# A state-space layer whose scan goes in chunks of 64 tokens instead of 128

**Trace summary.** One profiled execution on the slowest core, in us unless ns is written; L12 is line 12 of the kernel. 1 busy time (PEld: TensorE's weight loads), 2 busy tenths in 40 slices (PEclk: granted clock), 3 DMA queues, 4 the chain that ended last, 5 costly groups with the idle time before them and its releaser, 6 DMA issues.

```text
span 309.5 us, 6427 instructions; the slowest of 8 cores (305.6 to 309.5 us)
## 1 busy us (share of the span) xinstructions
PE 277.7 (90%) x2429; PEld 172.2 (56%) x2429; DVE 220.6 (71%) x460; ACT 208.9 (67%) x391; POOL 161.8 (52%) x187
## 2 busy tenths in 40 slices
PE   0688808899779999999999999999999999999995
PEld 0545805464245554554444444788776666466884
DVE  2569987786983455699798774788896397975453
ACT  1429755369999969979778663877996689971000
POOL 2346820059989742898908766568654630640300
PEclk9999965999999999999999999999999999999999
DMA  7999080000400003002130015031111010000001
GB/s 171 300 342 306 13 270 20 0 2 2 136 1 2 0 7 133 0 3 71 58 137 0 1 29 177 3 104 36 36 36 30 11 36 2 0 0 0 2 0 69
DMA packets 9118, 19.69 MB, mean 64 GB/s; under 512 B 1136, under 2 KB 5888, under 8 KB 8448
## 3 DMA queue, kind: packets, MB, share of 16 engines
q1 hardware_dynamic: 9088, 19.29, 19.8%
HBM read 18.23 MB, written 1.05 MB: 62 GB/s over the span
## 4 chain that ended last, share of the span: by engine, by line
PE 79%; DVE 9%; DMA 7%; SPq 1%; issue 1%; ACT 1%; POOL 0%; DVEq 0%; ACTq 0%; POOLq 0%
PE bank L669 14%; PE bank L671 13%; PE bank L670 13%; PE bank L1081 9%; PE bank L942 5%; DMA xbc<-w_x 4%; DMA xbc<-w_down 3%; PE bank L927 3%; PE bank L865 3%; PE bank L879 3%; PE bank L889 3%; PE bank L721 3%; PE bank L767 2%; DVE wx_l L1565 2%; DVE arena L1726 2%; PE bank L780 2%
## 5 line engine op out<-in xcount | busy, mean ns | idle before, releaser
L721 PE MATMUL bank<-xbc 128*128 128x128 bf16 (+1 forms) x110 | 12.0, 278 | 20.1 <-DMA xbc<-w_x 10.7
L1081 PE MATMUL bank<-gu_l,xbc 128*128 128x256 f32 x128 | 28.2, 380 | 0.0
L1081 PEld LDWEIGHTS bank<-gu_l,xbc 128*128 128x128 f32 x128 | 24.2, 190 | 4.1 <-DVE wd_l L1928 0.8
L669 PE MATMUL bank<-xh,gu_h 128*128 128x512 f16 (+1 forms) x68 | 26.2, 386 | 0.2 <-ACT arena L1214 0.2
L671 PE MATMUL bank<-xh,gu_l 128*128 128x512 f16 (+1 forms) x68 | 26.0, 383 | 0.0
L670 PE MATMUL bank<-xl,gu_h 128*128 128x512 f16 (+1 forms) x68 | 26.0, 383 | 0.0
L1897 DVE SCALAR_TENSOR_TENSOR xbc<-xbc,parm,bank 128x128 f32<-128x128 f32 x64 | 17.9, 342 | 9.3 <-PE bank L942 9.3
L1928 DVE SCALAR_TENSOR_TENSOR wd_l<-bank,gv,wd_l 128x256 f32<-128x256 f32 x32 | 14.0, 480 | 13.7 <-PE bank L1081 12.9
L1141 ACT ACTIVATE late<-bank,late 128x512 f32<-128x512 f32 x23 | 17.9, 778 | 8.7 <-PE bank L671 5.3
L1426 POOL TENSOR_TENSOR arena<-arena 128x512 f32<-128x512 f32 x15 | 19.1, 1274 | 5.6 <-DVE arena L1674 4.0
L721 PEld LDWEIGHTS bank<-xbc 128*128 128x128 bf16 (+1 forms) x110 | 9.6, 124 | 22.3 <-DMA xbc<-w_x 11.5
(11 more groups left out here) (287 smaller groups left out, 811.6 us busy)
## 6 DMA issues: line engine op xcount, KB each, us to landing
xbc<-w_x SPq DMA_DIRECT2D x4, 640.0 KB, 10.0
xbc<-w_down SPq DMA_DIRECT2D x1, 2176.0 KB, 10.0
gu_h<-w_z SPq DMA_DIRECT2D x4, 512.0 KB, 4.1
gu_l<-w_out SPq DMA_DIRECT2D x4, 512.0 KB, 4.9
arena<-c_rows SPq DMA_DIRECT2D x32, 64.0 KB, 2.0
xbc<-w_gu SPq DMA_DIRECT2D x1, 1152.0 KB, 23.3
arena<-x SPq DMA_DIRECT2D x2, 512.0 KB, 8.7
xbc<-w_gu SPq DMA_DIRECT2D x1, 1024.0 KB, 14.4
```

Of the source, the lines that this page charges most:

```text
L669: mm(o, wh, rh, start=start, stop=False)
L721: last = mm(b[0:m, 0:m], w, w, start=i == 0 and k == 0, stop=i == PIECES[j] - 1 and k + P >= width, skip_group_check=True)
L1081: last = mm(b[:, j * D:(j + 1) * D], xbc[:, n, span(2 * k + j)], wo[:, n, :], start=n == 2 * g, stop=n == 2 * g + 1)
```

**Starting point.**

- time, median of 3 runs: 312.69 us (311.24 to 341.28)
- time of the profiled execution: 311.55 us
- its span, slowest core: 309.5 us (all cores 305.6 to 309.5)
- TensorE busy: 277.7 us, 90%
- weight loads, beside it: 172.2 us, 56%
- VectorE busy: 220.6 us, 71%
- ScalarE busy: 208.9 us, 67%
- GpSimd busy: 161.8 us, 52%
- share of TensorE in the chain that ended last: 79%

**Computes.**

```python
x = layernorm(hidden)                                      # 4 x 1024 tokens, 256 wide
z, xBC, dt = split((x @ W_in + b_in) * mup_vector)         # 2048, 2048 + 2*256, 32
xBC = silu(conv1d(xBC, taps=4)); X, B, C = split(xBC)      # 32 heads of 64, 8 groups, state of 32
dt = softplus(dt + dt_bias); a = exp(dt * -exp(A_log))     # per head and token
state[t] = a[t] * state[t-1] + dt[t] * X[t] * B[t]         # associative_scan over the tokens
y = state . C + D * X
y = rmsnorm_by_group(y * silu(z)) * norm_w
out = hidden + y @ W_out + b_out + mixture_of_experts(x)   # top 2 of 8, and a shared expert
```

**Modification.** The chunk's 128 partitions now hold two chunks of 64 tokens, one on partitions 0 to 63 and one on 64 to 127, each with its own causal triangle and its own starting state, so 7 state updates link the 8 chunks. `diff`, `decays` and `weigh` take two groups at once, 64 columns for each head. C times B takes 64 by 64 blocks. The part within a chunk is split over the two row halves of the array in two turns, since a row half writes one bank per turn, with the carried part between the turns; the carried part takes 64 columns per matmul. States have five buffers in rotation, x by tokens has two, the buffers of the decays go from four of one group to two of two. The scan's order list is replaced; the order of the stage before stays. The core of the diff:

```diff
 SCAN = [
-    ("own rows", (0, 0)), ("hold", (0, 0)), ("E", (0, 0)), ("ffn", 0), ("scale c", (0, 0)), ("downs", 0),
-    ("own rows", (0, 1)), ("weigh", 0), ("rows c", (0, 0)), ("diff", 0), ("rows c", (0, 1)), ("weigh", 1),
-    ("diff", 1), ("diff", 2), ("hold", (0, 1)), ("G", (0, 0)), ("diff", 3), ("weigh", 2), ("G", (0, 1)),
-    ("load out", 0), ("pair", 0), ("E", (0, 1)), ("diff", 4), ("weigh", 3), ("bt", 0), ("load z", 0), ("diff", 5),
...
+    ("hold", (0, 0)), ("own rows", (0, 0)), ("bt", 0), ("downs", 0), ("ffn", 0), ("E", (0, 0)), ("diff", 0),
+    ("weigh", 0), ("G", 0), ("E", (0, 1)), ("st", 0), ("xt", (1, 0)), ("load z", 0), ("diff", 1),
+    ("own rows", (0, 1)), ("E", (1, 0)), ("pair", 0), ("diff", 2), ("weigh", 1), ("gram z", 0), ("scale c", (0, 0)),
+    ("hold", (0, 1)), ("xt", (1, 1)), ("weigh", 2), ("diff", 3), ("bt", 1), ("rows c", (0, 0)), ("pair", 1),
+    ("weigh", 3), ("scale c", (0, 1)), ("xt", (1, 2)), ("diff", 4), ("steps", (1, 0)), ("own rows", (1, 0)),
+    ("pair", 2), ("own rows", (1, 1)), ("spread z", 0), ("rows c", (0, 1)), ("hold", (1, 0)), ("steps", (1, 1)),
+    ("xt", (1, 3)), ("xt", (2, 0)), ("hold", (1, 1)), ("steps", (1, 2)), ("pair", 3), ("scale c", (1, 0)),
+    ("diff", 5), ("weigh", 4), ("largest z", 0), ("G", 1), ("weigh", 5), ("E", (1, 1)), ("high z", 0), ("st", 1),
...
+    ("diff", 15), ("weigh", 13), ("z", 5), ("load total", 0), ("pair", 12), ("weigh", 14), ("z", 6), ("pair", 13),
+    ("z", 7), ("ot", 0), ("weigh", 15), ("pair", 14), ("scale c", (3, 0)), ("gate y", 0), ("steps", (3, 3)),
+    ("pair", 15), ("gate y", 1), ("rows c", (2, 1)), ("ot", 1), ("gates", 0), ("rows c", (3, 0)), ("rows c", (3, 1)),
 ]
...
         crep = carve(G * P).rearrange("p (g i) -> p g i", g=G)
         at[0] = top
         more = [late[:, o:o + TT] for o in range(more_at, more_at + 4 * TT, TT)]
-        lb = [carve(4 * P) for _ in range(2)] + more[0:2]
-        mb = [carve(4 * P) for _ in range(2)] + more[2:4]
+        lb = [carve(4 * P) for _ in range(2)]
+        mb = [carve(4 * P) for _ in range(2)]
         at[0] = high
         bp = carve(G * 4 * S).rearrange("p (g h s) -> p g h s", g=G, h=4)
-        xd = carve(DS)
+        xd = [[carve(TT) for _ in range(4)], more]
 
         n_x, n_down = KC * NCONV * P, NF * D
         raw_z_flat = gu_h[:, :].bitcast(F32)[:, 0:KC * DS]
...
                     e = mm(eo[:, span(r)], head_of[:, r, :], cumb[b][:, span(q)], start=True, stop=True)
                 e.then_inc(a_full.sem, 1)
 
-            def c_times_b(q, b):
-                if q == 0:
-                    pe.wait_ge(s_ffn.sem, s_ffn.at(b))
+            def c_times_b(q):
+                if q < 2:
+                    pe.wait_ge(s_ffn.sem, s_ffn.at(q))
                 else:
-                    pe.wait_ge(s_m.sem, s_m.at(G * (q - 1) + 4 * b + 3))
-                pe.wait_ge(s_cm.sem, s_cm.at((q, b)))
-                for r in range(4):
-                    c = mm(acc_bank[b][:, span(r)], xbc[:, NX + b, span(q)], cm[:, 4 * b + r, :], start=True, stop=True)
+                    pe.wait_ge(s_m.sem, s_m.at(GH * (q - 2) + GH - 1))
+                for b in range(2):
+                    pe.wait_ge(s_cm.sem, s_cm.at((q, b)))
+                    for e in range(2):
+                        half = slice(q * P + e * HALF, q * P + (e + 1) * HALF)
+                        c = mm(acc_bank[q % 2][HALF * e:HALF * (e + 1), b * 4 * HALF:(b + 1) * 4 * HALF], xbc[:, NX + b, half],
+                               cm[:, 4 * b:4 * b + 4, e * HALF:(e + 1) * HALF], start=True, stop=True, skip_group_check=True)
                 c.then_inc(s_g.sem, 1)
 
-            def diff(s):
-
-                q, g = divmod(s, G)
-                part, r = divmod(g, 4)
-                b = a_slot(("diff", s))[:, :].rearrange("p (h e i) -> p h e i", h=4, e=2)
-                if r == 0:
-                    pe.wait_ge(s_held.sem, s_held.at((q, part)))
-                rows = held_rows[part].rearrange("p h (e i) -> p h e i", e=2)
-                on_diagonal, above, below = [laid[:, r, k, :] for k in range(3)]
-                for e, w in enumerate([[on_diagonal, below], [above, on_diagonal]]):
-                    for to in range(2):
-                        last = mm(b[HALF * to:HALF * (to + 1), :, e, :], w[to], rows[:, :, e, :], start=True, stop=True,
-                                  skip_group_check=True)
+            def diff(p):
+
+                q, gg = divmod(p, GH)
+                b = a_slot(("diff", p))[:, :].rearrange("p (k h i) -> p k h i", k=2, h=4)
+                if gg % 2 == 0:
+                    pe.wait_ge(s_held.sem, s_held.at((q, gg // 2)))
+                rows = held_rows[gg // 2].rearrange("p h (e i) -> p h e i", e=2)
+                for k in range(2):
+                    for e in range(2):
+                        last = mm(b[HALF * e:HALF * (e + 1), k, :, :], laid[:, 2 * gg % 4 + k, :], rows[:, :, e, :], start=True,
+                                  stop=True, skip_group_check=True)
                 last.then_inc(a_full.sem, 1)
 
             def x_tokens(q, r):
...
 
             def states(q):
 
-                b = d_slot(("st", q))
+                halves = range(2 - (q == Q - 1))
+                banks = [d_slot(("st", q, e)) for e in halves]
                 pe.wait_ge(d_done.sem, d_done.at(("bt", q)))
                 if q:
                     pe.wait_ge(s_xs.sem, s_xs.at((q, 3)))
                 else:
                     pe.wait_ge(d_done.sem, d_done.at(("xt", q, 3)))
                 for g in range(G):
+                    x = xd[q % 2][g // 2]
                     for h in range(4):
-                        last = mm(b[S * h:S * (h + 1), g * HP:(g + 1) * HP], bp[:, g, h, :],
-                                  xd[:, (4 * g + h) * HP:(4 * g + h + 1) * HP], start=True, stop=True,
-                                  skip_group_check=True)
-                last.then_inc(d_full.sem, 1)
+                        w = (4 * (g % 2) + h) * HP
+                        for e in halves:
+                            rows = slice(HALF * e, HALF * (e + 1))
+                            last = mm(banks[e][S * h:S * (h + 1), g * HP:(g + 1) * HP], bp[rows, g, h, :], x[rows, w:w + HP],
+                                      start=True, stop=True, skip_group_check=True)
+                last.then_inc(d_full.sem, len(halves))
 
             def carried(s):
 
                 q, g = divmod(s, G)
-                banks = [d_slot(("y", s)), d_slot(("y", s + 1))]
+                banks = [d_bank[d_bank_of[("y", s + pr)]] for pr in range(2)]
                 if g % 4 == 0:
                     pe.wait_ge(s_cs.sem, s_cs.at((q, g // 4)))
+                    pe.wait_ge(d_done.sem, d_done.at(("st", q, 0)))
+                for k in range(2):
+                    for e in range(2):
+                        half = slice(k * P + e * HALF, k * P + (e + 1) * HALF)
+                        for h in (0, 2, 1, 3):
+                            rows = slice(S * h, S * (h + 1))
+                            o = HP * (h % 2)
+                            mm(banks[h // 2][o:o + HP, half], sc[(2 * q + e) % 5][rows, g + k, :],
+                               crep[rows, g + k, e * HALF:(e + 1) * HALF], start=False, stop=True, skip_group_check=True)
+
+            def within(s, turn):
+
+                q, g = divmod(s, G)
+                if turn:
+                    pe.wait_ge(s_turn, s // 2 + 1)
+                    banks = [d_bank[d_bank_of[("y", s + pr)]] for pr in range(2)]
+                else:
+                    banks = [d_slot(("y", s)), d_slot(("y", s + 1))]
+                    pe.wait_ge(s_m.sem, s_m.at(s // 2))
                     if q:
-                        pe.wait_ge(d_done.sem, d_done.at(("st", q - 1)))
-                    else:
-                        pe.wait_ge(s_carry, 1)
+                        pe.wait_ge(s_xs.sem, s_xs.at((q, g // 2)))
                 for k in range(2):
-                    for h in (0, 2, 1, 3):
-                        rows = slice(S * h, S * (h + 1))
-                        e = h % 2
-                        mm(banks[h // 2][HP * e:HP * (e + 1), span(k)], sc[q % 2][rows, g + k, :], crep[rows, g + k, :],
-                           start=k == 0, stop=False, skip_group_check=True)
-
-            def within(s):
-
-                q, g = divmod(s, G)
-                if q:
-                    pe.wait_ge(s_xs.sem, s_xs.at((q, g // 2)))
-                for pr in range(2):
-                    b = d_bank[d_bank_of[("y", s + pr)]]
-                    for k in range(2):
-                        if pr == 0:
-                            pe.wait_ge(s_m.sem, s_m.at(s + k))
+                    for o in range(2):
                         for e in range(2):
-                            h = 2 * pr + e
-                            last = mm(b[HP * e:HP * (e + 1), span(k)],
-                                      xd[:, (4 * (g + k) + h) * HP:(4 * (g + k) + h + 1) * HP],
```

(164 more changed lines are left out.)

1 line of the change is left out of this document (removed).

**Effect.** Slower: a run takes 2.0% more time than it did.

The changed kernel took 317.42 us, median of 4 runs (317.1 to 319.05), against 312.04 us (4 runs) for the kernel before. The ratio is 1.020, with a 95% interval of 1.017 to 1.022: the change costs 5.4 us. In some executions the cores of one die run at a lower clock and take longer; medians here are over all runs, ratios and intervals over the runs without that. The profiled execution has spans of 310.3 to 314.8 us over the eight cores, 305.6 to 309.5 before.

What follows compares the result with a forecast made beforehand. The prediction took TensorE to bound the scan: 3.5, 4.6 and 6 us saved, 1.6 and 2.5 us added, so 10 us less; minus 2.5 us for stalls, net 7 to 8 us less, 305 us, range 298 to 316.

Steps and rivals of the forecast that it cites:

- C times B: In the scan on TensorE: half the columns, two column halves side by side, about 1.0 instead of 2.2 per chunk, 4.6 us less.
- the carried part: In the scan on TensorE: same columns in twice the matmuls, about 0.7 against 0.60 us a pair, 1.6 us more.
- likeliest case: Whole kernel: net 7 to 8 us less; chance 0.47 of being faster by over 2%.
- the change acts on the scan: Where the forecast placed the whole effect: the scan, roughly 195 to 260 us, with TensorE busy in practically every microsecond.
- The work saved on TensorE: In the scan: the sum of all savings and additions in TensorE's matmul stream, 10 us less.
- the within part: In the scan on TensorE: at 80 ns per 64-column record, 0.64 us against 1.02 a pair, 6 us less over 16 pairs.
- differences: In the scan on TensorE: decay differences of two groups cost what one did, 3.5 us less.
- states: In the scan on TensorE: seven state updates instead of three, with twice the matmuls, about 2.5 us more.
- The named danger: In the scan: small matmuls paced by count, 37 ns each, giving about 320 us; chance 0.17 of over 2% slower.
- The stalls: In the scan: new waits of TensorE, 2.5 us taken back from the gain.
- The reason given: In the scan: the carried part waits for its own chunk's state, behind weights, transposes and two VectorE links, and its first turn.
- VectorE's bill: In the scan: VectorE loses 11 us of weighing, gains about 5.5 us for four state updates, and does not become the limit.

**Why the prediction was wrong.**

The prediction was 305 us, 298 to 316, and its likeliest case was a gain of 7 to 8 us. Measured were 317.4 us, 5.4 more than before.

**The main cause was not in its sum.** It said that the change acts on the scan, and counted only there. But the scan's triangles of 64 tokens are also used ahead of it, in the sums of the decays of the earlier 512 tokens, and the change mends those with four more matmuls on half the rows. These four are the main cause of the loss. With them left out, the changed kernel took 0.999 of the time before (0.995 to 1.004); with them alone added to the kernel before, it took 321.35 us in place of 315.96, 4.4 to 5.4 us more. The step that failed is "the change acts on the scan".

How a few small matmuls come to 4.4 us at the scan's start is in the traces. From the first of the sums to the scan every core took 122.05 us before, within 0.02. After, the one core whose clock stayed full took 124.2 us, the three with one stretch of 3.4 us at the lower clock, 1.2 GHz, took 125.8 to 125.9, and the four with two such stretches 127.5 to 127.6. So 2.2 us are there without the clock. The sums themselves take 1.35 us more. All that follows them on TensorE comes later by this, and VectorE's queue with it: a multiply of 0.28 us now starts inside a GpSimd add and takes 1.10, which is 0.8 more, and TensorE waits for what stands behind it in VectorE's queue. Between the sums and the end of the experts' fifth block TensorE is idle for 4.8 us on every core, where it was 3.9 on the three cores that had the full clock there before.

The other 2.2 us, in the mean of the cores, are the clock, 1.6 to 1.7 us for each low stretch. It falls after the sums on four cores and after the long wait on seven, while TensorE has full work. Before, such a stretch fell on five cores too, but ahead of the wait for VectorE, and cost nothing: all eight took their 122.05 us. With the four matmuls made into one, which costs 0.46 us instead of 1.42, the low stretches lay ahead of the wait again, every core took 123.4 us, and the ratio was 1.007.

**The work saved on TensorE was forecast nearly right.** Ten us were expected. Added up piece by piece on core 3 at full clock, the within part went from 15.7 to 12.6 us, the carried part from 9.5 to 10.5, differences from 9.1 to 5.0, C times B from 8.4 to 3.8, states from 3.1 to 5.7: 45.8 to 37.6, 8.2 us less. The term that was mis-sized is the part within: the estimate of 80 ns for a record of 64 columns gave 0.64 us for a pair, and it was 0.78, so that part saved 3.1 us and not 6. The differences and the carried part came out better than expected, by 0.7 and 0.6 us. The named danger, 37 ns for every small matmul, did not come: 32 records in 0.62 us are 19 ns each.

**The stalls were mis-sized: 2.5 us were taken off, 7.9 us came** (idleness 8.4 in place of 0.5), as much as had been saved. The reason given, that the carried part waits for a state of its own chunk, was wrong: without that wait the ratio stayed at 1.019, and with the half-row matmuls gone as well at 1.000. Even then the first matmuls of a chunk's first pair, which read no state, stood still for 1.6 us until VectorE had added the state. What they wait for is a PSUM bank: a state takes two of the ring's three, and a pair needs two.

**VectorE's bill was too low.** The forecast gave it 5.5 us for four more updates at 0.69 us per instruction. They cost 10.2 us (three updates of 4.2 us before, seven of 14.4 after): the multiply, both inputs in SBUF, took 1.37 us in the mean beside GpSimd. With the four middle updates left out, and no half-row matmuls, the ratio was 0.991, against 1.000 with them: about 3 us, of which the two traces show 1.5 us in the scan stage, and the waits fell from 7.3 to 5.2 us. What holds the other 5 us is open. The traces point to banks that wait for the taking of y; the new order of the pieces was not tried alone.

The Trainium skill, "GPSIMD Engine Reference", Specifications, has it that GpSimd shares its SBUF interfaces with VectorE and contends with instructions of two SBUF inputs; the trace agrees, 0.28 against 1.10 us for the small multiply. The Trainium skill, "TensorEngine Tiling (Array Packing)", Key Properties, has it that a change of tiling mode drains TensorE. The runs fit that: each 64-row matmul of 32 columns between full-array ones costs 0.35 us, and one of 128 columns, the same columns in all, 0.46 and not 1.42. But a full-array matmul of 32 columns costs 0.22 us in the same stretch, so only the 0.13 us on top can be the change of mode, and no run takes that apart.

**What to carry to other kernels.**

When a change gives a shared constant a new meaning, cost every place that uses it, above all in stages that the change is not about: here a repair of four small matmuls cost about 5 us in a stage that the forecast did not look at, while 8 us of saved matmul work in the scan went into waits. Count banks like work: a piece that takes two places of a ring of three makes the next one wait until the other engine has given one back, whatever data it reads. And work taken off a saturated engine is only a gain if the next engine had room at that very place; an average of seven or eight tenths busy does not say so.

**What the runs showed that was not expected.**

A VectorE multiply of 128x128 whose inputs both lie in SBUF took 0.28 us when it started 0.2 us ahead of a GpSimd add, and 1.09 to 1.11 us when it started 0.3 us into that add of 1.27 us; it ended 0.15 us after that add. The taking of y, with an input from PSUM, kept 0.34 us throughout.

A stretch of 3.4 us at the lower clock costs nothing or 1.6 to 1.7 us by where it falls. On core 0 it lay at 80 to 83 us before, in front of a wait for VectorE, and at 88 to 92 us after, behind that wait.
